# Fifteen products of zeros instead of eleven at the head of TensorE's list, with their operand cleared first

### Which function is being tuned?

```python
x = x + _L0_conv_ref(_ln_c(x), ...)          # deformable attention
t = _to_tokens(x)
t = t + _L0_ffn_ref(_ln_t(t), ...)           # slots, two matmuls with gelu, combine
x = _from_tokens(t, x)

# in _L0_conv_ref, ahead of everything else:
mu = x.mean(axis=1, keepdims=True)
var = ((x - mu) ** 2).mean(axis=1, keepdims=True)
xn = (x - mu) / jnp.sqrt(var + 1e-06) * ln_g[None, :, None, None] + ln_b[None, :, None, None]
# ... q = einsum(xg, wq), offsets from a convolution of q, sampling, k, v, softmax(sim + bias), out_w
```

### What does the change do?

GpSimd clears `blank` before it fills `warm` and `minus_half`, so that this is the first instruction of its own list (four constants of the program stand ahead in both kernels). TensorE runs fifteen products of zeros instead of eleven before it waits for the first small operands.

```diff
@@ GpSimd
+                pool.memset(blank[:].bitcast(F32), 0.0).then_inc(g.blank_done, 1)
                 pool.memset(warm[:], 1.0).then_inc(g.warm_ready, 1)
                 pool.memset(minus_half[:], -0.5).then_inc(g.minus_half_ready, 1)
                 pool.wait_ge(g.minus_half_ready, 1)
-                pool.memset(blank[:].bitcast(F32), 0.0).then_inc(g.blank_done, 1)
                 pool.memset(attn[:], 0.0).then_inc(g.attn_zero, 1)
@@ TensorE
                 every_piece = range(FF_TILES)
                 pe.wait_ge(g.blank_done, 1)
-                keep_clock(11)
+                keep_clock(15)
                 pe.wait_ge(g.early, 16)
                 normed_channels(0)
```

### What did one profiled run look like?

The page is one execution under the profiler, slowest core; times in us unless marked ns, Lnnn a source line. Parts: engine busy times, 40 slices in busy tenths (PEclk is TensorE's granted clock), DMA queues, the critical chain, the costliest instruction groups (busy, mean ns, idle before and its releaser), DMA issues.

```text
span 187.3 us, 3055 instructions; the slowest of 8 cores (185.7 to 187.3 us)
## 1 busy us (share of the span) xinstructions
PE 178.9 (96%) x1122; PEld 145.7 (78%) x1122; DVE 105.3 (56%) x216; ACT 95.7 (51%) x188; POOL 76.4 (41%) x75
## 2 busy tenths in 40 slices
PE   6588999998999999999999999999999999999994
PEld 5446345445688879898988989898989998998993
DVE  1759886648768891585664388444810543422351
ACT  3159897779638974367042749737420253112320
POOL 2354139981930026366373005231700776362500
PEclk9879999999999999999999999999999999999999
DMA  5997000000034002310000000233000000000001
GB/s 117 219 322 264 0 5 2 0 3 0 0 84 143 0 0 56 83 35 0 2 0 3 2 0 0 61 82 84 0 32 0 28 0 3 0 0 0 3 0 56
DMA packets 5886, 7.92 MB, mean 42 GB/s; under 512 B 1008, under 2 KB 4720, under 8 KB 5872
## 3 DMA queue, kind: packets, MB, share of 16 engines
q1 hardware_dynamic: 5872, 7.73, 14.8%
HBM read 5.37 MB, written 0.52 MB: 31 GB/s over the span
## 4 chain that ended last, share of the span: by engine, by line
PE 84%; POOL 3%; DMA 3%; issue 3%; ACT 3%; DVE 1%; SPq 0%; DVEq 0%; POOLq 0%
PE bank L1389 39%; PE banks L1389 28%; DMA small_operands<-small 3%; PE banks L1534 3%; POOL logits L442 2%; PE bank L1631 2%; PE bank L1621 2%; PE bank L1548 2%; PE banks L1517 2%; ACT h L1106 1%; PE bank L1438 1%; ACT L1092 1%; PE bank L1586 1%; PE banks L1427 1%; POOL se_rn L432 1%
## 5 line engine op out<-in xcount | busy, mean ns | idle before, releaser
L396 POOL TENSOR_TENSOR hidden_lo<-h_f,hidden_hi 128x512 fp32r<-128x512 f32 x32 | 46.2, 1448 | 74.7 <-DVE hidden_hi L854 74.7
L1206 ACT ACTIVATE h_f<-bank,col_rec 128x512 f32<-128x512 f32 x32 | 21.9, 687 | 45.1 <-PE bank L1389 23.6
L1389 PE MATMUL banks<-comb_hi,hidden_hi 128*128 128x256 f32 x128 | 36.6, 286 | 0.0
L1389 PE MATMUL banks<-comb_lo,hidden_hi 128*128 128x256 f32 x128 | 36.2, 282 | 0.0
L1389 PE MATMUL banks<-comb_hi,hidden_lo 128*128 128x256 f32 x128 | 36.1, 282 | 0.0
L854 DVE CAST hidden_hi<-h_f 128x512 fp32r<-128x512 f32 x32 | 18.7, 588 | 26.1 <-ACT h_f L1206 14.0
L1389 PE MATMUL bank<-z_hi,disp_hi 128*128 128x512 f32 x64 | 26.0, 407 | 0.0
L1389 PE MATMUL bank<-z_lo,disp_hi 128*128 128x512 f32 x64 | 25.2, 394 | 0.0
L1389 PE MATMUL bank<-z_hi,disp_lo 128*128 128x512 f32 x64 | 25.2, 394 | 0.0
L1389 PEld LDWEIGHTS banks<-comb_hi,hidden_hi 128*128 128x128 f32 x128 | 24.4, 191 | 0.7 <-issue 0.4
L1389 PEld LDWEIGHTS banks<-comb_hi,hidden_lo 128*128 128x128 f32 x128 | 24.4, 191 | 0.3
(11 more groups left out here) (194 smaller groups left out, 359.8 us busy)
## 6 DMA issues: line engine op xcount, KB each, us to landing
w_in<-w SPq DMA_DIRECT2D x2, 1024.0 KB, 9.6
logits<-slot_embeds SPq DMA_DIRECT2D x1, 1024.0 KB, 10.4
turned<-blocks SPq DMA_DIRECT2D x16, 64.0 KB, 2.0
turned<-blocks SPq DMA_DIRECT2D x16, 48.0 KB, 2.0
small_operands<-small SPq DMA_DIRECT2D x1, 539.5 KB, 8.0
small_operands<-small SPq DMA_DIRECT2D x1, 521.5 KB, 8.0
xs<-x SPq DMA_DIRECT2D x2, 256.0 KB, 4.0
out<-xs SPq DMA_DIRECT2D x4, 128.0 KB, 1.7
```

Source lines behind the costliest of these rows:

```text
L396: pool.tensor_tensor(lo, h_f[:, i % 2], hi.bitcast(F32), ALU.subtract).then_inc(g.h_lo_ready, 1)
L1206: act.activation(h_f[:, i % 2], ring_bank("up", p, i)[:], ACT.Gelu, scale=col_rec[:, p, i // 2:i // 2 + 1])\
L1389: last = pe.matmul(ps, stationary[u], moving[v], start=first and i == 0 and j == 0, stop=final and i == len(steps) - 1 and j == len(TERMS) ...
```

### How fast was the old version?

| what | value |
|---|---|
| time, median of 3 runs | 188.2 us (187.78 to 188.8) |
| the profiled execution's own time, span of its slowest core | 189.12 us, 187.3 us |
| TensorE busy on the slowest core | 178.9 us, 96% of the span |
| share of the chain that ended last | PE 84%, POOL 3%, DMA 3%, ACT 3% |

### Did it help?

About level: a run takes 0.42% less time than it did.

| | before | after |
|---|---|---|
| time, median of 20 runs each | 188.97 us | 188.01 us |
| ratio to the kernel before, 95% interval | | 0.9958 (0.9941 to 0.9975) |
| span of the slowest core in the profiled execution | 187.3 us | 186.1 us |
| spans of its eight cores | 185.7 to 187.3 us | 185.2 to 186.1 us |
| cores whose first transposes or the queries after them ran at the slow pace | 3 (cores 0, 1, 6) | 0 |

The kernel became faster, by 0.42% with an interval from 0.25% to 0.59%, that is by about 0.8 us (0.0042 x 188.97). The ratio leaves out executions over 1.5% longer than the fastest of their kernel (three of 20 before and two of 20 after; in the two after, core 5 alone took 189.9 and 189.4 us); the two medians are taken over all runs and differ by 0.96 us. The kernel before stands at 188.97 us over 20 runs, above the 188.2 us of its first three.

A forecast was written before the change was run, and what follows sets the result against it. Where the change acts, only the first operands' arrival was taken to bound the kernel. A 1.0 us gain less 0 to 0.2 us delay gave about -0.9: 188.2 to 187.3, then 187.2 us for smaller spread; range 186.2 to 188.3 us.

The forecast's parts named there:

- the slow heads: First transposes on cores 0, 1 and 6 ran slowly, and these cores were longest; fast clock expected on all cores.
- The step that missed: Fast clock on all cores takes about 1.0 us from the slowest, 187.3 to 186.3 us; sum -0.9 us from 188.2 us.
- The extra step for the spread: After the sum gave 187.3 us, the shrinking spread of the runs before moved the forecast to 187.2 us.
- Its sums: TensorE's head: eleven products 5.06 us, about 0.44 each; four more add 0.9 to 1.8 us, busy until 6.5 to 7.9 us.
- The start 0.2 us earlier: Clearing can start near 0.72 instead of 0.92 us, so TensorE's products of zeros start about 0.2 us earlier.
- The delay of the transposes: First transposes start 0 to 0.6 us late on cores with data at 7.3 us; counted as 0 to 0.2 us.
- 1 us to spare: Cores whose data were there at 7.3 us can take late first transposes, so only 0 to 0.2 us counts.
- The strongest way to the other side: One core of eight gets no earlier clock and starts transposes 0.5 us late behind cold zeros: 188.7 us.

### Why was the prediction wrong, and what in it held?

**The main cause.** The four added products of zeros fill most of TensorE's idle time between the last such product and the first transposes. Before, with eleven products and 0.7 to 2.0 us of idle time, some cores ran the first transposes and the queries at the pace of 1.2 GHz, and the slowest of eight cores sets the time. With the four products alone, the clearing left where it was, the kernel took 0.9957 (0.9939 to 0.9975) of the time of before, the same as the whole change (0.9958); with the clearing moved alone it took 0.9985 (0.9963 to 1.0007). The four products are what made it faster; the interval of the second leaves at most 0.4% to the early start. With three products of zeros in place of fifteen all eight heads were slow and the kernel took 1.0098 (1.0065 to 1.0130) of the time of before.

**The mechanism.** The prediction read the slow heads (the stretch from the first transposes to about 12 us) of cores 0, 1 and 6 as the cause of their long spans, and expected none of them after. That held: the profile after has eight fast heads, and core 6 goes from its first transposes to the second queries in 2.47 us in place of 3.77 us.
Core 0 had a granted clock of 0.57 from 8 to 12 us after an idle stretch of 2.02 us, a mixture of its two levels, 1.2 and 2.4 GHz; in the same stretch its TensorE is busy 3.23 of 4.00 us after, and was 4.00 before. With eleven products started early, four more cores stood idle for 1.90 to 2.21 us, and all four had a granted clock of 0.57 to 0.64 in that stretch; no core that stood idle for 1.42 us or less had one under 1.00. With fifteen products the longest idle time in three profiled executions was 1.03 us.
Cores 1 and 6 are another case. The median of their eleven products was 628 ns and so was the shortest, so they had not sped up when the products ended, and they were slow after 0.77 and 1.29 us of idle time, where core 7, with the same 5.06 us for its eleven, was fast after 0.73 us. With fifteen products no profiled core was slow there. Whether it is the idle time that matters on such a core, or only that more work stands ahead of the transposes, these runs do not tell.
The Trainium skill ("TensorE: Matmul & The Clock Gate", Part 1, "What's actually happening") says that 1.2 GHz is the state at rest, that activity releases the fast clock, and that the same kernel shows a different number of slow products from run to run. The traces agree as far as they go: the same eleven products took 4.29 us on core 0 and 5.06 us on core 1 in one execution, at 628 ns for the slow ones and 389 ns for the shortest.

**The step that missed: the size of the gain, read from one execution and taken off a base that did not belong to it.** The prediction took 1.0 us from the slowest span of its profile (187.3 to 186.3 us), counted up to 0.2 us back, took that off a base of 188.2 us, and went on to 187.2 us because the spread would shrink too. Measured was a ratio of 0.9958, about 0.8 us off a base of 188.97 us. In the profile three of eight cores had slow heads, and one of them was the slowest; that execution itself took 189.12 us. The base of 188.2 us was the median of three runs (187.78 to 188.8 us), all of them shorter than it. Taken off the profiled execution's own 189.12 us, the same 1.0 us gives 188.1 us, and 188.01 us was measured. So nearly all of the 0.8 us between the predicted 187.2 us and the measured time, which is inside the range of 186.2 to 188.3 us, is the base (188.97 less 188.2). As a gain, the 1.0 us was 0.8 us by the ratio. The extra step for the spread had no row behind it.

How much the slow heads cost differs from chip to chip. On one, 74 of 240 core spans of the kernel before were over 186.7 us, in 29 of 30 executions at least one, and its slowest span was 187.47 us in the mean, against 186.66 us with fifteen products alone (0.81 us). On another it was 16 of 160, in 9 of 20 executions, and 186.77 us, against 186.19 us with the change (0.58 us). The gain depends on how often at least one core of eight has a slow head, and a single profile does not show that.

**Its sums.** Fifteen products at the slow pace from 1.3 us, by its own terms 5.06 and 1.8 us, end at 8.2 us and not at 7.9 us, and 5.06 us for eleven is 0.46 us each and not 0.44 us. Nothing hung on it: after the change they end at 6.60 to 7.79 us.

**The start 0.2 us earlier.** It is there (1.50 to 1.30 us) and had no term of its own in the sum. Alone it took 0.9985 (0.9963 to 1.0007) of the time of before, no effect beyond the interval.

**The delay of the transposes.** It was counted at 0 to 0.2 us, with the claim that a delay at the head is still there at the end. The claim held. But the reason given, that the cores whose data come early have 1 us to spare, did not hold: it is measured against the 187.3 us of the slow core, and against the 186.3 us that the prediction expected after, two of them (186.1 us) had 0.2 us. Four cores after (1, 2, 5 and 7) start the transposes right behind the zeros, and the mean start is 7.36 us against 7.52 us before, as the loads came a little earlier. With twenty-seven products the transposes started 2.25 us later than with fifteen (9.57 against 7.32 us, one profiled execution each) and the mean span grew by 2.00 us.

**The strongest way to the other side**, a core that stays slow and starts late too (188.7 us), did not come up: of the 144 core spans of the changed kernel behind the ratio none is over 186.7 us, and none of their mean granted clocks is under 0.995.

### What carries over to other kernels?

Where an engine's clock depends on what it did just before, look at the idle stretch between the filler and the first real work, core by core, and fill it up to about the arrival of the data: four more products here brought 0.4%, eight more (with the clearing first) the same, though on six of eight cores they left no idle time, and sixteen more cost 0.8%, all against the eleven of before. In a kernel timed by its slowest core, a fault that hits some cores in some executions costs more than its mean (mean span 0.15 us, slowest span 0.58 us), so size it by how often any core has it, from several executions, and not from one profile. The smaller the effect, the more runs its base needs, and a gain read from one execution belongs to that execution's own time: the median of three runs was 0.8 us low here, as much as the whole gain.

### What did the runs show of the hardware that was not expected?

**The granted clock of a stretch can read 1.00 while TensorE runs slowly.** Core 6 of the kernel before, TensorE alone from 8 to 12 us (window, its length, PE busy (x instructions), granted clock, DMA share, GB/s):
```profile
8.00:12.00 4.00, 4.00 (x21) 1.00 0.69 209
```
and the same core after:
```profile
8.00:12.00 4.00, 3.23 (x21) 1.00 0.75 215
```
The durations give it away, by the line's own view, before and then after (duration ns min/median/max):
```profile
L1415 PE MATMUL banks<-small_operands,xn_tok x4: 421/421/476, 7.8 to 8.5; 128*128 128x128 f32 x4
```
```profile
L1415 PE MATMUL banks<-small_operands,xn_tok x4: 272/273/327, 7.0 to 7.4; 128*128 128x128 f32 x4
```
On cores 1 and 6 none of the eleven products ahead had been faster than 628 ns, and on core 0 one had taken 389 ns before the head turned slow again; only the second kind shows in the mean granted clock (0.991). With three products of zeros all eight heads are slow and the mean clock of every core still reads 0.999 or 1.000. The same page of the Trainium skill (Part 1, "Seeing it yourself") warns that the clock's events in a trace are not to be fully trusted one by one; the rows above are a case in which the granted clock and the durations disagree.

**Transposes follow the clock too.** The same page of the Trainium skill (Part 4, "PE-mode transpose") gives about 275 ns for a 128x128 transpose in one kernel, after a figure for bf16, and says that the full clock does not engage for transposes. The fp32 ones here took 272 ns where the pace was fast, close to the first figure; but as the same transposes took 421 ns where it was slow, the measurement decides against the second.

**A slow head can last.** With three products of zeros, core 7 was slow up to 20 us, and its span was 189.8 us. Eight later products of zeros took 3.72 us on it and 2.09 us on core 5 of the same execution, whose span was 186.2 us:
```profile
16.05 3.72 PE L1400 MATMUL banks<-blank 128*128 128x512 f32 x8
```
```profile
13.65 2.09 PE L1400 MATMUL banks<-blank 128*128 128x512 f32 x8
```

**A fast head does not make every core short.** With fifteen products and the clearing where it was, core 6 has fast transposes but a span of 187.0 us. One of TensorE's waits up to 40 us (us in total, times, longest), and the row of ScalarE that led to it:
```profile
PE banks L1517 <- ACT h L1106: 1.5, 1, 1.5
```
```profile
19.26 0.42 ACT L1229 ACTIVATE h_f<-logits 128x256 f32<-128x256 f32 x1 [1.98 <-DMA logits<-slot_embeds]
```
Core 0 of the same profile, 185.9 us long, waits 0.3 us there, and its ScalarE 0.75 us for the same load:
```profile
18.08 0.42 ACT L1229 ACTIVATE h_f<-logits 128x256 f32<-128x256 f32 x1 [0.75 <-DMA logits<-slot_embeds]
```
So on core 6 the load of the slot embeddings (`logits<-slot_embeds`) came late and held up ScalarE's list. Core 1 of the kernel with eleven products and the clearing first shows the same with a fast head: 1.83 us for that load on ScalarE, then 1.4 us on TensorE, and a span of 187.1 us. A long core is thus not always a slow head, and the count of spans over 186.7 us holds both kinds. Core 6 is one of the six such spans that remained of 96; the other five were not in the profiled execution.
